# Attention with 32 heads on eight cores: when second-half tiles, weight splits and transfers are issued

## The edit

At the start of block 4 the transfer of `second_k` into raw_C is issued first, then those of queries 0 (raw_B) and queries 1 (raw_A); before, queries 0 came after the first `KN`, and the two others after all keys and values of half 0. The two query tiles lose their wait on `g_full`; the keys tile gets a wait on `e_done`, the experts' last addition. In each of rounds 0 to 3, `fill(g)` stands ahead of `PV g` and no longer behind `brought`. The (w_v4, 1) tile was split in two places (one half at the end of round 1, the other after `KT 4` in round 2) and now is in one (both halves after `KT 4` in round 2). In round 5 the transfers of the last output weights (raw_E) and of packed chunk 2 stand right behind `KT 7`, ahead of the output weights of round 6; before, they came behind them, at the round's end.

```diff
@@ attention2_steps
-    out = [("begin",), ("KN", 0, 0), ("W", queries(0)), ("KN", 1, 0), *turned(4),
+    out = [("begin",), ("W", second_k), ("W", queries(0)), ("W", queries(1)), ("KN", 0, 0), ("KN", 1, 0), *turned(4),
            ("KN", 2, 0), ("KN", 3, 0), *[("V", m, 0) for m in range(CT)], *[("KN", m, 0) for m in range(CT, KVT)],
-           ("W", queries(1)), ("W", second_k), ("QT", 0), ("W", ("B", "w_o4", 0)), ("KT", 0), ("V", CT, 0), *split(second_k, 2), ("W", ("C", "w_v4", 1)),
+           ("QT", 0), ("W", ("B", "w_o4", 0)), ("KT", 0), ("V", CT, 0), *split(second_k, 2), ("W", ("C", "w_v4", 1)),
...
-        brought = {half - 1: [("PK", 0), ("SC", 0), ("PK", 1), ("SC", 1)], half + 1: [("PK", 2), ("SC", 2), ("W", ("E", "w_o4", n_kv - 1)), ("PK", 3)],
+        brought = {half - 1: [("PK", 0), ("SC", 0), ("PK", 1), ("SC", 1)], half + 1: [("SC", 2), ("PK", 3)],
...
-                *([("Wo", g - 1)] if g else []), *of("KT", g + 2), *(second[2:] if g == 2 else []), *b, *([("W", ("B", "w_o4", g + 1))] if g < plain else []),
+                *([("Wo", g - 1)] if g else []), *of("KT", g + 2), *([("W", ("E", "w_o4", n_kv - 1)), ("PK", 2)] if g == half + 1 else []),
+                *(second if g == 2 else []), *b, *([("W", ("B", "w_o4", g + 1))] if g < plain else []),
...
-                *([("W", ("C", "w_xk", 0))] if g == 2 else []), ("PV" if g < plain else "PP", g), *brought, *fill(g), *(second[0:2] if g == 1 else [])]
+                *([("W", ("C", "w_xk", 0))] if g == 2 else []), *fill(g), ("PV" if g < plain else "PP", g), *brought]
@@ block.sync, step W
-                    if block == 4 and slot != "C":
+                    if block == 4 and slot != "C" and not (dram == "w_q4" and i < 2):
                         sp.wait_ge(sem("g_full"), c.at("g_full"))
...
+                    if block == 4 and dram == "w_k4":
+                        sp.wait_ge(sem("e_done"), c.at("e_done"))
```

## The program it belongs to

```python
def _L2_xattn_ref(latents, context, Wq, Wk, Wv, Wo, q_norm_w, k_norm_w):
    kv = jnp.concatenate([context, latents], axis=1)          # 512 + 256 rows
    q = rms_norm(heads(latents @ Wq), q_norm_w)               # 32 heads
    k = rms_norm(heads(kv @ Wk), k_norm_w)                    # 8 heads
    v = heads(kv @ Wv)                                        # 8 heads
    probs = softmax(q @ k.T / sqrt(128))                      # 4 query heads share one k, v
    return (probs @ v) @ Wo
x = x + _L2_xattn_ref(_layernorm(x), ctx_4096, ...)
x = x + _L2_ffn_ref(_layernorm(x), ...)                       # weights packed as 4-bit numbers
```

## Baseline

| | |
|---|---|
| median of 3 runs | 697.84 us (696.48 to 698.46) |
| the profiled execution | 695.71 us |
| its span, slowest core (1) | 693.9 us |
| spans of the eight cores | 680.0 to 693.9 us |
| TensorE matmul busy on core 1 | 659.6 us (95%) |
| VectorE, ScalarE, GpSimd busy | 447.1, 340.2, 119.0 us |
| block 4 on TensorE, core 1 | about 431 to 627 us |

### Its profile

How to read it: one execution, slowest core, us unless ns; L and a number is a source line. 1 busy time by engine, 2 the same in 40 slices (tenths; PEclk the granted TensorE clock), 3 DMA queues, 4 the chain that set the end, 5 groups by cost and what they waited for, 6 DMA issues and landing times.

```text
span 693.9 us, 10206 instructions; the slowest of 8 cores (680.0 to 693.9 us)
## 1 busy us (share of the span) xinstructions
PE 659.6 (95%) x3846; PEld 552.8 (80%) x3846; DVE 447.1 (64%) x830; ACT 340.2 (49%) x746; POOL 119.0 (17%) x122
## 2 busy tenths in 40 slices
PE   6899899999999999999999999998998999889996
PEld 2599688888888888898886788886887889758763
DVE  5777738777776777677785768324455438667623
ACT  3556527666655566566573344535557447411101
POOL 1100011222212122122221000001331236500000
PEclk9999999999999999999999999999999999999999
DMA  7567401111111111111103343135232455576910
GB/s 216 165 189 209 178 1 62 61 62 61 61 62 61 62 61 61 62 60 63 61 0 122 122 181 123 60 90 215 70 120 115 182 166 199 154 280 205 298 52 8
DMA packets 15632, 79.49 MB, mean 115 GB/s; under 512 B 2336, under 2 KB 2592, under 8 KB 8544
## 3 DMA queue, kind: packets, MB, share of 16 engines
q1 hardware_dynamic: 15584, 78.84, 34.2%
HBM read 78.70 MB, written 0.13 MB: 114 GB/s over the span
## 4 chain that ended last, share of the span: by engine, by line
PE 69%; DVE 12%; DMA 8%; issue 5%; ACT 3%; POOL 2%; SPq 0%; POOLq 0%; ACTq 0%; DVEq 0%
PE banks L752 16%; PE banks L754 15%; PE banks L753 15%; PE banks L1003 6%; PE banks L770 5%; PE banks L959 3%; PE banks L774 2%; DMA scale<-in_scale_w 2%; DMA raw_C<-in_w_k 2%; DMA pk<-in_packed_w 1%; DVE w_A_lo L1496 1%; PE banks L1034 1%; DVE PT_lo L1352 1%; DVE w_B_lo L1496 1%; DMA raw_B<-in_w_v 1%
## 5 line engine op out<-in xcount | busy, mean ns | idle before, releaser
L1742 POOL TENSOR_SCALAR prob<-prob,rinv 128x768 f32<-128x768 f32 x80 | 72.5, 909 | 346.2 <-DVE rinv L1530 346.2
L1307 ACT ACTIVATE PT_hi<-banks 128x384 fp32r<-128x384 f32 x160 | 70.0, 490 | 55.8 <-PE banks L1003 55.5
L1352 DVE TENSOR_TENSOR PT_lo<-banks,PT_hi 128x384 fp32r<-128x384 f32 x160 | 80.9, 546 | 0.7 <-ACT PT_hi L1307 0.7
L1003 PE MATMUL banks<-ident,prob 128*128 128x128 f32 x480 | 66.9, 275 | 5.7 <-DVE PT_lo L1352 4.9
L1003 PEld LDWEIGHTS banks<-ident,prob 128*128 128x128 f32 x480 | 54.0, 140 | 10.2 <-issue 6.1
L1300 ACT ACTIVATE prob<-banks,nbias 128x768 f32<-128x768 f32 x64 | 58.0, 907 | 4.0 <-DVE nbias L1518 3.3
L1518 DVE TENSOR_REDUCE nbias<-banks 128x1 f32<-128x768 f32 x64 | 59.9, 938 | 0.0
L752 PE MATMUL banks<-KX_hi,QX_hi 128*128 128x512 f32 (+1 forms) x160 | 56.0, 350 | 0.0
L753 PE MATMUL banks<-KX_lo,QX_hi 128*128 128x512 f32 (+1 forms) x160 | 54.3, 339 | 0.0
L754 PE MATMUL banks<-KX_hi,QX_lo 128*128 128x512 f32 (+1 forms) x160 | 54.3, 339 | 0.0
L752 PE MATMUL banks<-PT_hi,VX_hi 128*128 128x512 f32 (+1 forms) x144 | 53.2, 369 | 0.0
(11 more groups left out here) (292 smaller groups left out, 1602.4 us busy)
## 6 DMA issues: line engine op xcount, KB each, us to landing
raw_B<-in_w_o SPq DMA_DIRECT2D x15, 1024.0 KB, 5.0
raw_A<-in_w_q SPq DMA_DIRECT2D x12, 1024.0 KB, 5.0
scale<-in_scale_w SPq DMA_DIRECT2D x6, 1024.0 KB, 13.0
raw_A<-in_w_ex SPq DMA_DIRECT2D x4, 1024.0 KB, 6.1
raw_B<-in_w_ex SPq DMA_DIRECT2D x4, 1024.0 KB, 6.1
raw_C<-in_w_k SPq DMA_DIRECT2D x3, 1024.0 KB, 10.6
raw_A<-in_w_gu SPq DMA_DIRECT2D x6, 512.0 KB, 3.5
raw_Q<-in_w_q SPq DMA_DIRECT2D x3, 1024.0 KB, 7.6
```

Of the source, the lines that this page charges most:

```text
L1003: m = nc.tensor.transpose(t[:, m_ * P:m_ * P + P], probs(block, u)[:, kk:kk + P], ident[:, :])
L1307: copy(turned_probs(block, u, 0, half), src, ACT.Copy).then_inc(sem("hi"), 1)
L1352: tt_(dst, src, f32(hi_), ALU.subtract).then_inc(sem(done), 1)
L1742: nc.gpsimd.tensor_scalar(p[:, :], p[:, :], rinv[:, u % 4:u % 4 + 1], 1.0, ALU.mult, ALU.mult)\
```

## Forecast, written ahead of the run

The slowest core was bound by four TensorE waits in block 4 and the slow clock behind them. With them mostly gone, core 5 is slowest at 681.5; plus 1.8 and 1.2 gives 684.5 us, range 682 to 689, 8 in 10 in 680.5 to 690.

## Timing with the edit

New time over old: 0.9873, so faster.

The changed kernel takes 689.6 us (median), the kernel before 697.9 in the runs beside it: the ratio is 0.9873, with a 95% interval of 0.9853 to 0.9892, so 8.8 us less. Executions in which one die took over 1% longer than the other at a lower granted clock (here two of six, 698.95 and 709.46 us) count in a median and are left out of every ratio, so a ratio is not quite the quotient of the medians beside it. The forecast was 684.5 us, 13.4 less. The direction and the mechanisms held.

What follows compares the result with a forecast made beforehand.

Steps and rivals of the forecast that it cites:

- (a): Last block: its chain of packed chunks keeps part of the gain; one slow landing costs 5.2 us, giving 689.7; chance 0.11.
- (c): Block 4: waits for PT_lo stay as OX and keys hold ACT and DVE; 3.39 + 1.7 us, 689.6; chance 0.05.
- Part 1: Block 4's first w_C wait goes with the early keys transfer: 4.6 us on core 1, 1.99 on core 5.
- the sum: Whole kernel: core 1 to 679.7, core 5 to 681.5 as slowest, 12.4 us under 693.9; forecast 684.5.
- Part 2: Key tiles ahead of value product: PT_lo waits of 0.93 and 2.46 go, 3.39 us everywhere, plus 1.7 on cores 1, 5.
- Part 3: Round 2, split in one place: a new TensorE wait for w_C_lo costs 0.9 us, between 0.7 and 3.3.
- Part 4: Earlier raw_E and pk2: the 4.02 us wait ahead of Wp goes, 0.3 left, or 1.75 by DS 0's row.
- Part 5: Round 3: pk0 goes out 6 us later; no cost taken, 3.0 late plus 1.7 if it took 11.6 again.
- my two signs of being wrong: Profile after: DS 0 waits for pk0, or the slowest core has feed-forward waits that core 1 had not.
- (b): Block 4's first wait stays since ACT or DVE frees the bank: 2.8 us more, 687.3; chance 0.06.
- (e): Block 4: some other wait ends where the old did, so no gain, near 697.8; chance 0.02.
- (d): Round 4: pk0 too late for DS 0, slower than before, 699.6 at a 22 us landing; chance of slower 0.03.

Runs made afterwards that it cites:

- after: The changed kernel, all parts of the change against the kernel before: 689.6 us against 697.9; its two repeats on other chips took 683.4 and 683.2 us.
- before again: The kernel before, unchanged, run for a second trace against itself: 700.1 us against 700.3, ratio 0.9998.
- part 1 alone: Only the second_k and queries 0 and 1 transfers issued at block 4's begin, against the kernel before: 699.5 us against 700.3.

## Review

### Why the prediction was right and where it missed

The median, 689.6, lies inside the 680.5 to 690 given for 8 in 10, and just outside the forecast's own range of 682 to 689. (The three upward terms named for that range, 2.4, 1.45 and 1.7, add up to 690.1 and not to 689.) The time is also the one that rivals (a) and (c) gave, 689.7 and 689.6, but both waits for PT_lo are gone, and the slowest core of after has no wait for a chunk ahead of the last product of the feed-forward. So the number had another cause than theirs.

**Part 1** held: the keys tile is issued some 24 us earlier (436.8 on core 2, against 461.0 in the earlier trace rows), w_C_hi starts behind VX_hi with no wait for it, and core 2 has VX_lo and qvar done 0.56 us before TensorE comes (477.28 to 477.84), where I had 0.6 to spare. Its worth is 3.1 us, measured from after's side; the sum had 2.0 on core 5 and 4.6 on core 1.

**Part 2** held on every core: 3.39 us of waiting gone, nothing of the 0 to 0.3 that OX might have left.

**Part 3** was rightly found, rightly placed and nearly rightly sized as a wait (0.99 for 0.9), but its cost was mis-sized: the removal gave back 2.0 us. I had the 1.7 of slow clock only at the far end of the bound. On one core it came one time in three; for the slowest of eight it has to be in the sum.

**Part 4** was sized too high: no wait was left, for my 0.3. DS 2 on core 2:

```profile
599.10 2.75 POOL L1746 TENSOR_SCALAR prob<-prob,rinv 128x768 f32<-128x768 f32 x2 [3.36 <-DVE rinv L1534]
...
599.57 1.58 DVE L1623 TENSOR_SCALAR raw_A<-pk 128x1024 int32<-128x1024 int32 x2
```

DS 2 took 0.29 more than the 1.29 of the earlier trace rows, and POOL's pair 0.96 more than its 1.79; by the row of DS 0 it would have been 2.32 more. That row was the wrong one to measure DS 2 by: DS 0's two instructions took 0.82 and 2.87 us in the trace of before. Beside the long one ran a split of output weights, which POOL does not do in round 6, and it is the second of the pair, not the first that the prediction names. The Trainium skill's "SBUF — State Buffer", section "SBUF: two separate sides", says that a VectorE instruction in a two-port mode and a GpSimd instruction take a shared port pair as a lock, which whichever starts first keeps for its whole instruction. The trace agrees. DS 2 came at 599.57, when the first scaling instruction had some 0.4 us to go, and lost 0.3; the second scaling instruction then took 1.86 us for 0.9. DS 1 took 3.64 us beside POOL and 1.29 without. Whether these instructions run in a two-port mode no row says; their times fit it.

**Part 5** held: pk0 goes out at 566.0 on core 2 and DS 0 starts at 574.4, 8.3 us later, at 3.62 us and with no wait for the transfer. That the 11.6 us of the earlier trace rows was due to the tiles ahead of it was not tested.

**The sum** is where it failed. Two terms of it are not of the change at all:

- *The level.* I took the 693.9 of one execution and its slowest core as what the kernel before takes. On a chip without the 0.81 the slowest core of before is at 690.9 in the median: core 1 had the longest of both variable waits, and 3.0 of the expected 12.4 us were that luck. The end of the sum was good: 681.5 us for the slowest core after, and 681.6 measured there; 683.3 for the profiled execution, 683.5 measured. That it was so close is partly luck as well, as part 3 stood in it 1.1 us too cheap and part 4 0.3 too dear.
- *The clock of unchanged code.* The sum has no term for it. The profiled execution of after lost 8.1 us to it on the slowest core, and the other three that count have mean clocks on die 0 of the same order (0.976 to 0.989). The median of before, 2.1 over its profiled execution, held a hint that other executions had something that the trace lacked; I called it luck in landings and clock and put back 1.2 of it. Whether those other executions of before had the stretches isn't recorded. That they did is argued from the levels (697.9, like 700.3 where they are shown, not 692.8), not shown.

Of what I said would show it, the spans "within some 5 us, near 680" came out as 680.4 to 687.2 for that reason, and the slow clock "except by chance" stood behind the new wait on three cores. Neither of my two signs of being wrong came. Rival (a) was a small real thing and did not decide; (b), (c) and (e) fell with the waits, and (d) with DS 0's row.

### What to carry to other kernels

When the time is that of the slowest of eight cores, a saving worked out on the core that was slowest in one trace can be too large, here by 3.0 us of 12.4. Take the waits that all cores share as sure, the ones that vary by core at their middle, and end at the level of the cores, not of the core. A wait of 1 us on every core can cost more than 1 us, since some core's clock may fall behind it; here its removal gave 2.0. Before borrowing the time of one step for another, look at what the other engine did beside each of the two: DS 0 and DS 2 are the same work, and only DS 0 had a split beside it. Before moving a step into another's place, look on the engine that makes the operand for a hole of its length; here one half of a split, 1.06 us, went almost whole into 0.96 us that ACT had idle.

### What the runs showed of the hardware

- A granted clock of 0.81 on all four cores of a die, with TensorE busy throughout, in the experts (395 to 440 us) and the feed-forward (620 to 655 us) and nowhere else in the traces of the two kernels. The trace with part 1 alone has it in the middle of block 4 as well. The dense attention from 100 to 370 us reads 1.00 on core 2 of after, in the same execution:

```profile
100.00:370.00 270.00, 267.67 (x1631) 236.10 (x1629) 197.83 (x381) 167.20 (x355) 58.05 (x64) 1.00 0.16 57
```

  It was long on die 0 in the trace of after and on die 1 in that of before again, shorter on the other die each time. It was in all four traces of one chip, and in none of the seven traces of two others. The Trainium skill's "TensorE: Matmul & The Clock Gate", section "Part 1: The HAM clock gate", tells of a third clock state of 13/16 that takes a whole die when three or more of its cores run dense matmuls. By the same section of the Trainium skill it lasts while the load lasts. The value and the die agree with the traces; that such a load brings it and keeps it does not, as the row above shows, and the measurement decides.
- How often a wait of TensorE was followed by the lower level (1.2 GHz), mostly at a cost of about 1.7 us, counted on the eight cores of every trace that has the wait: the 0.93 us wait in 0 of 32 cases, the new one of 1.0 us in 15 of 48 (8 of 24 in the three traces of after), the 2.46 us wait in 25 of 32. Which core it falls on changed from trace to trace, and why is open.
- VectorE's two instructions of 128x1024 on int32 took 1.29 us alone and 3.64 beside GpSimd's split of output weights, and that pair 5.64 for 4.73; beside two short GpSimd instructions they took 1.58 (the rows stand above).
